# The order of VectorE's work where a mixture-of-experts stage starts: the third block's norm moves behind five other pieces

## The chip, the cores and the metric
The kernel runs on one core of a Trainium2 chip. The metric is the device time of one execution in microseconds (us). Runs of the kernel before the change were timed three times, and one more execution was profiled.

## What is computed
One decoder layer on x of shape (2, 1024, 256) in float32: a Mamba-2 style recurrent mixer with a small memory, added to x; cross attention of 16 heads to a context of 154 tokens, added; and a feed-forward stage with 8 experts, each token going to the one expert with the largest logit. Only the last part and its start matter here:

```python
x = x + _L0_attn_ref(_layernorm(x), ...)
x = x + _L0_xattn_ref(_layernorm(x), ctx_1024, mask, ...)
x = x + _L0_ffn_ref(_layernorm(x), Wr, br, W1, b1, W2, b2)

logits = xf @ Wr.T + br
expert_idx = jnp.argmax(logits, axis=-1)
h = relu(einsum('td,efd->etf', xf, W1) + b1[:, None, :])
y = einsum('etf,edf->etd', h, W2) + b2[:, None, :]
out = y[expert_idx, arange(tokens)]
```

## The kernel before
The 2048 tokens are 16 tiles of 128 (`NT` = 16). Each engine has its own program, written out by hand, and takes it in order; semaphores tie the programs together. There is no planner.

Cross attention runs tile by tile. For each finished tile GpSimd adds the heads (`add_heads`, L624), SyncE stores the rows to DRAM (L475), VectorE takes the sums of the layer norm (`row_stats`, L1484, `center`, L1505 and L1511), TensorE turns the centered tile (`turn_tokens`, L2245), ScalarE copies it out (`keep_tokens`, L1015), TensorE computes its 8 logits (`route`, L2253) and VectorE keeps them (`keep_logits`, L1516).

Tokens are then sorted by expert into 23 blocks of 128 rows (`NB` = 23), one expert to a block. The first five blocks (`NA` = 5) hold tokens of the first 12 tiles only, so they can start while the last four tiles are still being routed; the rest is placed when all 16 are known. The prologue of the expert stage is therefore interleaved with the last two tiles.

For a block n the work is:
- GpSimd gathers its rows from DRAM into `xs`, part of `xres` (`fetch`, L646), four blocks ahead.
- VectorE norms them into `x3n`, which the profile names featT (`norm_rows(n)`, L1701); it waits for the gather.
- TensorE turns them (`turn_rows(n, p)`, L2330), VectorE copies the turned rows into `xsT`, part of ybuf (`keep_xs(n, p)`, L1695).
- VectorE and ScalarE each stage one half of the expert's W1 (`stage_up(n)`, L1718; L1060). The expert's number is read from memory into a register by the engine's queue first (`value_load`), at L1705, L1715 and L1721 on VectorE.
- TensorE computes `up(n, p)`, 32 matmuls of 128x128 (L2340); it waits for `xsT_ready` and for both staged halves.
- VectorE does bias and relu of the first half of the hidden values (`relu_half(n)`, L1711), ScalarE of the second (L1053).
- TensorE computes `down(n, p)`, 16 matmuls (L2351). The first of them waits for all loads of W2 too (`w2_loaded`, L2389), of which the last two are issued by SyncE at L468.
- VectorE adds bias and residual (`finish(n)`, L1725 and L1735), GpSimd scatters the rows to the output (L653).

In `finish(n)` VectorE also copies the turned rows of block n + 2 and norms block n + 3. TensorE's order at the start of the stage is

```python
turn_rows(0, 0); keep_busy(3, 4); up(0, 0); turn_rows(1, 1)
turn_tokens(NT - 2)
up(1, 1); route(NT - 2); turn_rows(2, 0); turn_tokens(NT - 1)
pe.wait_ge(S("w2_loaded"), 16 * 2 * NE)
down(0, 0, False); route(NT - 1); step(1, 1, False)
```

where `keep_busy` issues matmuls whose result nobody reads (L1842). ScalarE's order there is relu of block 0, staging for block 2, the square root of the last four tiles' variances (L1019, with a table load ahead of it), relu of block 1.

Of the kernel before, what the change touches and what calls it, by code (L numbers as in the profile page):

```python
# [75 lines left out]
def build(nc, a, out):  # L76
# [3 lines left out]
    with ExitStack() as ctx:  # L80
# [1010 lines left out]
        def _(dve):  # L1091
# [4 lines left out]
            def row_stats(q):  # L1096
                dve.wait_ge(S(f"x_loaded{q}"), 16)
                for t in range(4 * q, 4 * q + 4):
                    dve.bn_stats(stats[:, t, :], xres[:, t, :]).then_inc(S("bn_done"), 1)
# [20 lines left out]
            def norm_rows(tiles):  # L1120
                for t in tiles:
                    if t >= XG and t % 2 == 0:
                        dve.wait_ge(S("xn_turned"), (t - XG) // 2 + 1)
                    dve.tensor_scalar(xn[:, t % XG, :], xres[:, t, :], nrm[:, 5, t:t + 1], nrm[:, 3, t:t + 1],
                                      ALU.subtract, ALU.mult).then_inc(S("xn_ready"), 1)
# [377 lines left out]
            def center(t):  # L1503
                dve.wait_ge(S("bn_done"), 2 * NT + t + 1)
                i = dve.bn_aggr(mv[:, t, :], stats[:, t, :]).then_inc(S("ln_agg"), 1)  # L1505
                dve.wait_ge(S("ln_agg"), 2 * NT + t + 1)
                if t in (TA - 1, NT - 1):
                    dve.sem_inc(dve_once, reached("ln3_var_1" if t < TA else "ln3_var_2"))
                if t >= 2:
                    dve.wait_ge(S("x3_turned"), t - 1)  # L1510
                dve.tensor_scalar(xc[t % 2], xres[:, t, :], mv[:, t, 0:1], None, ALU.subtract).then_inc(S("x3_ready"), 1)  # L1511

            def keep_logits(t):
                dve.wait_ge(S("route_mm"), t + 1)
                dve.wait_ge(S("hT_ready"), min(t + 6, NT - 2))
                dve.tensor_copy(route_raw[:, t, :], bank[7][:, 0:NE]).then_inc(S("logits_ready"), 1)  # L1516
# [15 lines left out]
            def row_rstd3(part, r):  # L1532
                dve.wait_ge(act_once, at(f"ln3_sd_{part}"))
                dve.reciprocal(mv[:, r, 1], nrm[:, 0, r]).then_inc(dve_once, reached(f"ln3_rstd_{part}"))
                dve.wait_ge(dve_once, at(f"ln3_rstd_{part}"))

            def find_experts(part, r, lg, best):
                n, ht = r.stop - r.start, hot[:, r, :]
                dve.wait_ge(S("logits_ready"), r.stop)
                link(dve.tensor_tensor(lg, route_raw[:, r, :], along(mv[:, r, 1], NE), ALU.mult))  # L1540
                link(dve.tensor_tensor(lg, lg, across(br_row, n), ALU.add))
                link(dve.tensor_reduce(best, lg, AX, ALU.max))
                link(dve.tensor_tensor(ht, lg, along(best, NE), ALU.is_equal))
                link(dve.tensor_tensor(ht, ht, across(desc, n), ALU.mult))
                link(dve.tensor_reduce(best, ht, AX, ALU.max))
                dve.tensor_tensor(ht, across(desc, n), along(best, NE), ALU.is_equal).then_inc(dve_once, reached(f"hot_ready_{part}"))
                dve.wait_ge(dve_once, at(f"hot_ready_{part}"))
# [103 lines left out]
            def sum_tiles_2():  # L1651
                for t in range(TA, NT):
                    i = dve.tensor_tensor(sum_b[:, PADS + t, :], sum_b[:, PADS + t - 1, :], hot[:, t, :], ALU.add)
                    if t < NT - 1:
                        link(i)
                i.then_inc(dve_once, reached("prefix_ready_2"))
# [26 lines left out]
            def find_rows_2():  # L1683
                late = slice(NA, NB)
                dve.wait_ge(pe_once, at("found_mm_2"))
                link(dve.tensor_reduce(found[:, late], bank[7][:, FOUND_AT:FOUND_AT + 2 * NZB].rearrange("p (a n) -> p n a", a=2), AX, ALU.add))
                link(dve.tensor_scalar(nowhere[:, late], found[:, late], 0.0, float(NOWHERE), ALU.is_equal, ALU.mult))
                dve.tensor_scalar(take_i[:, late], found[:, late], -1.0, 0.0, ALU.add, ALU.max).then_inc(S("route_step"), 1)
                links[0] += 1
                link(dve.scalar_tensor_tensor(put_i[:, late], found[:, late], -1.0, nowhere[:, late], ALU.add, ALU.add))  # L1690
                dve.sem_inc(dve_once, reached("rows_found_2"))

            def keep_xs(n, p):
                dve.wait_ge(S("xs_turned"), n + 1)
                dve.tensor_copy(xsT[:, p, :, :], bank[6][:, 0:D].rearrange("p (k n) -> p k n", k=KD)).then_inc(S("xsT_ready"), 1)  # L1695
# [8 lines left out]
            def relu_half(n):  # L1704
                e = dve.value_load(expert_i[0:1, n:n + 1], min_val=0, max_val=NE - 1)  # L1705
                p = n % 2
                dve.wait_ge(S("up_mm"), 2 * n + 1)
                if n >= 2:
                    dve.wait_ge(S("down_mm"), n - 1)
                for f in range(4):  # L1710
                    i = dve.tensor_scalar(hidT[:, p, f, :], bank[2 * p][:, f * P:(f + 1) * P], b1_cols[:, ds(e * NFF + f, 1)], 0.0, ALU.add, ALU.max)  # L1711
                i.then_inc(S("hT_half_a"), 1)

            def stage_up(n):
                e = dve.value_load(expert_i[0:1, n:n + 1], min_val=0, max_val=NE - 1)  # L1715
                if n >= 2:
                    dve.wait_ge(S("up_mm"), 2 * (n - 1))
                dve.tensor_copy(w1_now[0][n % 2], w1[:, ds(e, 1), 0, :].rearrange("p a f -> p (a f)")).then_inc(S("w1_now_a"), 1)  # L1718

            def finish(n):  # L1720
                e = dve.value_load(expert_i[0:1, n:n + 1], min_val=0, max_val=NE - 1)  # L1721
                p = n % 2
                if n >= 2:
                    dve.wait_ge(S(f"out_stored{p}"), 8 * (n - p))
                dve.tensor_tensor(yo[:, p, :], xs[:, n % XB, 0:D], b2_rows[:, ds(e, 1), :].rearrange("p a d -> p (a d)"), ALU.add  # L1725
                                  ).then_inc(S("yo_part"), 1)
                if n == NA - 2:
                    norm_rows(NA)
                if n + 2 < NB:
                    keep_xs(n + 2, p)  # L1730
                if n + 3 < NB and n != NA - 3:
                    norm_rows(n + 3)
                dve.wait_ge(S("yo_part"), n + 1)
                dve.wait_ge(S("down_mm"), n + 1)
                dve.tensor_tensor(yo[:, p, :], yo[:, p, :], bank[4 + p][:, 0:D], ALU.add).then_inc(S("yo_ready"), 1)  # L1735
# [9 lines left out]
            stage_up(1)  # L1745
            row_stats(NT - 2)
            center(NT - 2)
            norm_rows(2)
            row_stats(NT - 1)
            center(NT - 1)  # L1750
            keep_xs(1, 1)
            relu_half(0)
            stage_up(2)
            for n in range(NB):
                if n + 1 < NB:
                    relu_half(n + 1)
                if n == 0:
                    keep_logits(NT - 2)
                if n + 3 < NB:
                    stage_up(n + 3)  # L1760
                if n == 0:
                    dve.wait_ge(S("w2_loaded"), 16 * 2 * NE)
                finish(n)
                if n == 0:
                    keep_logits(NT - 1)
                    dve.wait_ge(S("x2_stored"), 16 * (NT - TA))
                    row_rstd3(2, slice(TA, NT))
                    find_experts(2, slice(TA, NT), logits_2, best_2)
                    sum_tiles_2()
                if n == 1:  # L1770
                    place_tokens_2()
                if n == 2:
                    find_rows_2()
# [675 lines left out]
```

## Time and profile before

| | us |
|---|---|
| median of 3 runs | 628.75 |
| the three runs | 627.77, 628.75, 629.45 |
| the profiled execution | 630.69 |
| its span, first to last instruction | 628.9 |
| busy in the span: TensorE matmul | 577.5 (92%) |
| VectorE | 403.2 (64%) |
| ScalarE | 328.3 (52%) |
| GpSimd | 171.6 (27%) |
| TensorE's granted clock, mean | 0.987 |

A busy share is an average over stages that differ, so the table says only that TensorE is occupied nearly throughout. In the profile PE is TensorE, PEld its weight loads, DVE VectorE, ACT ScalarE, POOL GpSimd, SP SyncE; a q behind a name is that engine's queue. Times in rows count from the start of the span. The expert stage runs from about 440 us to the end.

### The profile page before, as it was taken

How to read it: one execution, taken by the hardware profiler on the slowest of the kernel's cores; microseconds unless marked ns; L12 is line 12 of the kernel's file. 1: busy time of each engine (PE TensorE's matmuls, PEld its weight loads, DVE VectorE, ACT ScalarE, POOL GpSimd, SP SyncE). 2: the span in 40 equal slices, each digit the busy share in tenths (PEclk: the TensorE clock that was granted, in tenths of full speed). 3: DMA queues.
4: the chain of work that ended last, by engine and by line, in shares of the span. 5: the costliest groups of instructions: out<-in, count | busy, mean ns of one | idle time of the engine just before them, and what ended most of it. 6: DMA issues, size and time to landing. Idle time of an engine off the chain costs nothing.

```text
span 628.9 us, 14105 instructions
## 1 busy us (share of the span) xinstructions
PE 577.5 (92%) x4830; PEld 456.8 (73%) x4831; DVE 403.2 (64%) x997; ACT 328.3 (52%) x711; POOL 171.6 (27%) x190
## 2 busy tenths in 40 slices
PE   7999998989988899887999999998799999999995
PEld 5444456767766465554888888888788999999994
DVE  4985798999998772466455655577656444444441
ACT  3887995778686412356665566565222222332220
POOL 0300016776864300741000000001312233222221
PEclk9999999999999799999999999999899999999999
DMA  8100125646551931007100000042601101111100
GB/s 256 50 1 0 29 89 163 193 146 197 156 156 36 359 155 68 3 1 232 47 11 18 19 19 10 19 153 78 184 18 36 35 29 37 32 37 33 29 16 0
DMA packets 47294, 49.53 MB, mean 79 GB/s; under 512 B 7623, under 2 KB 41643, under 8 KB 47243
## 3 DMA queue, kind: packets, MB, share of 16 engines
q1 hardware_dynamic: 41882, 43.65, 21.6%
q0 software_dynamic: 2208, 5.14, 2.9%
q8 instruction: 31, 0.51, 0.3%
q10 hardware_dynamic: 3152, 0.07, 0.3%
q14 instruction: 21, 0.16, 0.1%
HBM read 39.24 MB, written 5.26 MB: 71 GB/s over the span
## 4 chain that ended last, share of the span: by engine, by line
PE 61%; DVE 20%; issue 7%; ACT 5%; POOL 2%; DMA 2%; DVEq 1%; POOLq 0%; ACTq 0%
PE banks L2340 12%; PE banks L2351 12%; PE banks L1808 7%; DVE arena L1257 4%; PE banks L2191 4%; DVE arena L1233 3%; PE banks L2216 3%; PE banks L2223 2%; PE banks L2236 2%; DVE arena L1182 2%; PE banks L2103 2%; PE banks L2232 2%; PE banks L2092 2%; DVE ybuf L1474 2%; DVE arena L1243 1%
## 5 line engine op out<-in xcount | busy, mean ns | idle before, releaser
L1053 ACT ACTIVATE prob_b<-banks,gate_w 128x128 f32<-128x128 f32 x92 | 26.2, 368 | 116.0 <-PE banks L2340 115.8
L2340 PE MATMUL banks<-ybuf 128*128 128x128 f32 x560 | 80.3, 278 | 4.4 <-DVE ybuf L1695 4.4
L2351 PE MATMUL banks<-arena,prob_b 128*128 x368 | 83.2, 380 | 0.9 <-issue 0.9
L2340 PEld LDWEIGHTS banks<-ybuf 128*128 128x128 f32 x560 | 72.9, 194 | 5.8 <-DVE ybuf L1695 5.0
L2351 PEld LDWEIGHTS banks<-arena,prob_b 128*128 128x128 f32 x368 | 68.3, 190 | 9.3 <-issue 1.1
L1808 PE MATMUL banks<-featT,ybuf 128*128 128x512 f32 x160 | 70.2, 594 | 1.1 <-ACT featT L692 1.1
L1808 PEld LDWEIGHTS banks<-featT,ybuf 128*128 128x128 f32 x160 | 29.8, 190 | 36.6 <-issue 35.0
L1182 DVE SCALAR_TENSOR_TENSOR arena<-arena,conv_w 128x512 f32<-128x512 f32 x72 | 48.9, 748 | 11.3 <-ACT arena L706 11.3
L1474 DVE TENSOR_REDUCE ybuf<-banks 128x12 f32<-128x1848 f32 (+1 forms) x32 | 46.1, 1441 | 15.6 <-PE banks L2191 15.6
L653 POOL DMA_INDIRECT out<-featT,dts x23 | 23.1, 1004 | 120.2 <-DVE featT L1735 119.9
L624 POOL TENSOR_TENSOR xres<-xres,ybuf 128x256 f32 (+1 forms) x16 | 12.6, 786 | 129.2 <-DVE ybuf L1494 129.1
L1711 DVE TENSOR_SCALAR prob_b<-banks,gate_w 128x128 f32<-128x128 f32 x92 | 26.0, 345 | 28.5 <-PE banks L2340 27.5
L506 POOL TENSOR_TENSOR arena<-arena 128x1024 f32<-128x1024 f32 x16 | 37.9, 2370 | 19.2 <-DVE arena L1226 11.4
L739 ACT ACTIVATE arena<-arena,dts 128x128 f32<-128x128 f32 x112 | 34.3, 388 | 6.6 <-DMA arena<-cum_rows 5.6
L2340 PE MATMUL banks<-ybuf,w_out 128*128 128x128 f32 x176 | 35.0, 282 | 0.0
L990 ACT ACTIVATE prob_b<-banks 122x2048 f32<-122x2048 f32 x16 | 30.0, 1877 | 7.5 <-PE banks L2216 7.5
L1923 PEld LDWEIGHTS banks<-w_out,arena 128*128 128x128 f32 x128 | 23.4, 190 | 12.0 <-DVE arena L1264 7.6
L1923 PE MATMUL banks<-w_out,arena 128*128 128x256 f32 x128 | 30.9, 384 | 1.0 <-DVE arena L1264 1.0
L646 POOL DMA_INDIRECT xres<-x_rows,dts x23 | 23.8, 1036 | 25.3 <-issue 15.0
L2191 PE MATMUL banks<-arena 32*128 32x154 f32 x512 | 25.9, 314 | 4.3 <-DVE ybuf L1474 1.1
L1480 DVE TENSOR_TENSOR arena<-arena,banks 128x512 f32<-128x512 f32 x16 | 11.0, 688 | 28.7 <-PE banks L2204 28.7
L1735 DVE TENSOR_TENSOR featT<-featT,banks 128x256 f32<-128x256 f32 x23 | 9.7, 421 | 29.6 <-PE banks L2351 29.6
(404 smaller groups left out, 1246.4 us busy)
## 6 DMA issues: line engine op xcount, KB each, us to landing
arena<-cum_rows SPq DMA_DIRECT2D x16, 512.0 KB, 4.6
arena<-W1T SPq DMA_DIRECT2D x8, 1024.0 KB, 11.5
arena<-W2T SPq DMA_DIRECT2D x8, 1024.0 KB, 8.8
arena<-arena SPq DMA_DIRECT2D x16, 320.0 KB, 3.2
featT<-ecum_rows SPq DMA_DIRECT2D x30, 128.0 KB, 3.0
xres<-x SPq DMA_DIRECT2D x4, 512.0 KB, 10.9
x_rows<-xres SPq DMA_DIRECT2D x16, 128.0 KB, 2.3
ybuf<-attn_in_wT SPq DMA_DIRECT2D x1, 1288.0 KB, 7.1
```

The lines of the kernel that those rows point to most:

```text
L506: pool.tensor_tensor(lmat[:, p, :, :], lmat[:, p, :, :], gmat[:, p, :].unsqueeze(1).broadcast_to([P, H, P]), ALU.mult).then_inc(S("m_ready ...
L739: i = act.activation(lmat[:, p, h, :], cum_all[:, p, h, :], ACT.Relu, bias=cum[:, ds(t * H + h, 1)], scale=-1.0)
L990: act.activation(prob_m[0:KM, :, :, :].rearrange("p h g n -> p h (g n)"), quad[0:KM, :, :], ACT.Exp).then_inc(S("prob_m_ready"), 1)
L1053: i = act.activation(hidT[:, p, f, :], bank[2 * p + 1][:, (f - 4) * P:(f - 3) * P], ACT.Relu, bias=b1_cols[:, ds(e * NFF + f, 1)])
L1182: i = dve.scalar_tensor_tensor(acc, raws[j][:, g, k:k + BLK], conv_w[:, g, k:k + 1], acc, ALU.mult, ALU.add)
L1474: dve.tensor_reduce(for_part.rearrange("p g h -> p h g"), quad[:, :, 0:n * LK].rearrange("p h (g n) -> p h g n", g=n), AX, ALU.max).then_i ...
L1711: i = dve.tensor_scalar(hidT[:, p, f, :], bank[2 * p][:, f * P:(f + 1) * P], b1_cols[:, ds(e * NFF + f, 1)], 0.0, ALU.add, ALU.max)
L1808: m = pe.matmul(in_bank(kind, n)[:, :], w_in[:, k, f * P:(f + 1) * P], featT[:, k, blk * BLK:(blk + 1) * BLK], start=(k == 0), stop=(k == ...
L1923: m = pe.matmul(bank[7][:, 0:D], gated[:, p, k, :], w_out[:, k, :], start=(k == 0), stop=(k == NZ - 1))
L2191: m = pe.matmul(quad[:, h, i * LK:(i + 1) * LK], qT[r, t % 3, g0 + i, :], keys[r, t // TB, g0 + i, :], start=True, stop=True)
L2340: m = pe.matmul(bank[2 * p + half][:, f * P:(f + 1) * P], w1_now[k][p][:, (4 * half + f) * P:(4 * half + f + 1) * P], xsT[:, p, k, :], sta ...
L2351: m = pe.matmul(bank[4 + p][:, 0:D], hidT[:, p, f, :], w2_of[:, ds(e * NFF + f, 1), :].rearrange("p a n -> p (a n)"), start=(f == 0), stop ...
```

## The change
In VectorE's program, ahead of the loop over the blocks, the norm of block 2 moves from behind tile 14's centering to the end of the prologue. The relu of block 0 and the copy of block 1's turned rows move ahead of tile 15's sums and centering.

```diff
             row_stats(NT - 2)
             center(NT - 2)
-            norm_rows(2)
+            relu_half(0)
+            keep_xs(1, 1)
             row_stats(NT - 1)
             center(NT - 1)
-            keep_xs(1, 1)
-            relu_half(0)
             stage_up(2)
+            norm_rows(2)
             for n in range(NB):
                 if n + 1 < NB:
                     relu_half(n + 1)
```

## Rows read from the trace of the kernel before

**Rows 1.** The page: TensorE's granted clock in 40 slices of the span, in tenths.
```profile
PEclk9999999999999799999999999999899999999999
```

**Rows 2.** The chain in order of time, 438 to 480: start, length, what.
```profile
442.94 6.43 DMA xres<-x_rows,dts
...
457.83 0.85 issue
458.69 3.72 PE banks L2351 x16
```

**Rows 3.** VectorE's timeline: start, length, instruction, idle time before it and releaser.
```profile
446.56 0.35 DVE L1511 TENSOR_SCALAR prob_b<-xres,mv 128x256 f32<-128x256 f32 x1
449.40 0.41 DVE L1701 TENSOR_SCALAR featT<-xres 128x256 f32<-128x256 f32 x1 [2.48 <-DMA xres<-x_rows,dts]
...
450.52 0.35 DVE L1511 TENSOR_SCALAR dts<-xres,mv 128x256 f32<-128x256 f32 x1 [0.16 <-DVE mv L1505]
450.79 0.42 DVE L1695 COPY ybuf<-banks 128x256 f32<-128x256 f32 x1
451.33 1.13 DVE L1711 TENSOR_SCALAR prob_b<-banks,gate_w 128x128 f32<-128x128 f32 x4
452.50 0.69 DVE L1718 COPY ybuf<-arena 128x1024 f32 x1
...
457.11 0.17 DVE L1516 COPY dts<-banks 128x8 f32<-128x8 f32 x1 [1.85 <-PE banks L2253]
```

**Rows 4.** TensorE's timeline of the same stretch.
```profile
444.16 3.74 PE L2340 MATMUL banks<-ybuf 128*128 128x128 f32 x32
447.74 0.38 PE L2330 MATMUL banks<-ident,featT 128*128 128x128 f32 x2
...
451.26 0.49 PE L2340 MATMUL banks<-ybuf 128*128 128x128 f32 x2 [2.92 <-DVE ybuf L1695]
...
456.56 0.51 PE L2253 MATMUL banks<-gate_w,w_valT 128*128 128x8 f32 x4
...
457.42 0.41 PE L2245 MATMUL banks<-ident,dts 128*128 128x128 f32 x2
```

**Rows 5.** Stretches: length; PE, PEld, DVE, ACT, POOL busy; clock; DMA share, GB/s.
```profile
452.50:455.80 3.30, 3.30 (x19) 3.30 (x18) 1.91 (x5) 0.25 (x1) 0.00 (x0) 0.51 0.12 41
...
210.60:212.90 2.30, 0.08 (x2) 0.00 (x0) 2.30 (x2) 1.21 (x3) 2.24 (x4) 1.00 1.03 406
...
213.80:220.70 6.90, 6.90 (x31) 3.92 (x30) 6.83 (x27) 1.74 (x5) 0.50 (x5) 0.52 1.02 416
191.40:193.00 1.60, 0.12 (x2) 0.11 (x2) 1.51 (x4) 1.43 (x3) 1.52 (x3) 1.00 0.00 0
...
234.20:234.40 0.20, 0.20 (x4) 0.19 (x2) 0.20 (x3) 0.00 (x0) 0.00 (x0) 0.50 0.00 0
...
452.00:453.00 1.00, 1.00 (x9) 1.00 (x9) 0.96 (x3) 0.74 (x2) 0.00 (x0) 0.80 0.84 269
```

**Rows 6.** TensorE's timeline of a later block: its up projection and what follows.
```profile
494.72 3.73 PE L2340 MATMUL banks<-ybuf 128*128 128x128 f32 x32
...
498.29 0.38 PE L2330 MATMUL banks<-ident,featT 128*128 128x128 f32 x2
```

**Rows 7.** Queues: VectorE's loading of the expert's number, 440 to 480; TensorE's W2 wait.
```profile
L1705 DVEq TENSOR_LOAD <-gate_w x4: 302/309/419, 450.6 to 475.8; - x4
...
L2389 PEldq EVENT_SEMAPHORE  x1: 51/51/51, 457.6 to 457.6; - x1
```

**Rows 8.** ScalarE's timeline: the square root of the last tiles' variances.
```profile
452.45 0.30 ACT L1019 ACTIVATE nrm<-mv,eps_col 128x4 f32<-128x4 f32 x1
```

**Rows 9.** The last two loads of W2: issue, min/median/max ns and us to landing.
```profile
L468 SPq DMA_DIRECT2D arena<-W2T x2: 397/518/640, 443.2 to 443.7; - x2
...
DMA to landing us min/median/max: 7.1/8.6/10.0
```

**Rows 10.** TensorE's timeline ahead of the fall of the clock at 234.
```profile
232.11 0.30 PE L1992 MATMUL banks<-arena 128*128 128x1 bf16 x6 [0.49 <-DVE arena L1353]
```

## The prediction
> **What bounds the kernel now.** I read the page's clock row first, then the chain that ended last, in order of time, around the edited lines, then VectorE's and TensorE's own timelines there, and last the transfers. The page's clock row is below full in only two of the 40 slices [rows 1]; the second of them, the 29th, is 440 to 456 us, where the edited lines run. The chain in that stretch shows the reader one long foreign piece: 6.43 us of a transfer into xres, the gather of the third expert block's rows. Behind it the chain has short pieces of VectorE and then TensorE; later there is 0.85 us of issue ahead of the first down projection at 458.69 [rows 2]. From 458.69 on each engine's work hangs on another engine's and no longer on an early transfer.
>
> VectorE's timeline says why. It ends tile 14's centering at 446.91, and its next instruction is the third block's norm, which starts at 449.40 after 2.48 us idle, released by the gather. The engine takes its program in order, so tile 15's sums, the copy of the second block's turned rows (450.79) and the first block's relu (451.33) all stand behind that wait [rows 3]. On TensorE the second block's rows were turned at 447.74, done at 448.12; nothing is computed until `up(1, 1)` starts at 451.26, 2.92 us idle, released by that copy [rows 4]. The idle gap has a second price. From 452.5 to 455.8 the granted clock is 0.51, the lower of the two levels (1.2 GHz), after TensorE had done nothing from 448.34 to 451.26 [rows 5]. The same 32 matmuls of a later block take 3.57 us from their start to the next instruction's (494.72 to 498.29), these take 5.30 (451.26 to 456.56) [rows 4, 6].
>
> **The change, part by part.** No instruction is added or taken away and no transfer is issued at a moved place: only VectorE's order changes. The third block's norm goes behind relu(0), the copy, tile 15's sums and the first operand's staging for block 2.
>
> *relu(0) first.* Its input, the first half of `up(0, 0)`, was computed from 444.16 on, half of 3.57 us, so it is there by 446.0 [rows 4, 6]. Before the relu VectorE's queue loads the expert's number (0.30 us and the register work behind it). In the old order the relu started 0.81 us after the start of the centering ahead of it (451.33 less 450.52), the loading being the longer of the two ways, as the load starts at 450.6 [rows 3, 7]. I take the same: 446.56 + 0.81 = 447.37. Its bounds are 446.91, if the loading were hidden, and 447.72, if it began only when the centering ends.
>
> *The copy.* Relu to next instruction is 1.17 us (451.33 to 452.50), so it starts at 448.54; its turned rows are there since 448.12, so the relu ahead of it costs 0.4 us and not its whole length [rows 3, 4]. TensorE starts 0.47 us after the copy's start (450.79 to 451.26): 449.01. Gained on the gap: 451.26 less 449.01 = **2.25 us**; with the bounds of the relu's start, and a copy not before 448.2, it is 1.9 to 2.6.
>
> *Tile 15's sums, staging, norm.* In the old order norm and sums together took 1.39 us (449.40 to 450.79), staging takes 0.69. The copy ends at 448.96, so sums, staging and norm end at 448.96 + 1.39 + 0.69 = 451.04, and near 451.5 with a wait of some 0.5 us for the expert's number ahead of staging. The norm then waits for nothing, its gather landed at 449.37 (442.94 + 6.43); its reader is `turn_rows(2, 0)`, which comes behind the route matmuls and so not before 452.6, a cover of about 1.1 us. What the norm overran that by would be lost one to one. relu(1) follows at 451.5 and takes 1.17, done before the logits' copy is due at 453.1 [rows 2, 3]. ScalarE's square root still ends at 452.75, because its table load stands behind staging it does anyway; its relu of block 1 follows near 453.0, about when `up(1, 1)` has ended, and is read far later, by the second down projection [rows 8].
>
> *The clock.* A gap of 2.92 us becomes 448.34 to 449.01, 0.67 us. Pauses in this trace to compare: from 191.4 to 193.0 TensorE was busy for 0.12 of 1.6 us and the clock stayed at 1.00; from 210.6 to 212.9 it was busy for 0.08 of 2.3 us, and the clock was at 0.52 over 213.8 to 220.7 [rows 5]. 0.67 us is well below the pause that passed, so I take `up(1, 1)` at full clock: 5.30 less 3.57 = **1.73 us**. The bounds are 0 and 1.73. The Trainium skill (TensorE: Matmul & The Clock Gate, Part 1: The HAM clock gate (the "warmup" mystery)) says that the gate looks at the engine's recent activity in windows that don't start with the kernel, so the same pause can be answered in one execution and pass in another. By it the 1.73 is what this execution lost and other executions may lose more or less; the trace, one execution, can't show that, but two falls behind pauses of over 2 us agree with the cause.
>
> *What comes next.* The route matmuls start at 449.01 + 3.57 = 452.58; the logits' copy 0.55 later (456.56 to 457.11) at 453.13, tile 15's turning 0.31 later (to 457.42) at 453.44, the first down projection 1.27 later (to 458.69) at 454.71 [rows 2, 3, 4, 6]. But `down(0, 0)` also waits for every load of W2. The second of the last two is issued at 443.7 and needs 10.0 us: 453.7 [rows 9]. In the old order TensorE's queue passed that wait at 457.6 and the matmuls came 1.1 us later [rows 7]; so the bound of W2 is 453.7 + 1.1 = 454.8, a tenth later than the other. VectorE's `finish(0)` waits for the same loads, and would come there near 454.6, after they have landed. So the first down projection starts at 454.8 and not 458.69: 2.25 + 1.73 less 0.1 for W2 = **3.9 us**, and all that follows, relative to it, stays as it is.
>
> **The sum.** The profiled execution took 630.69 us with a span of 628.9; less 3.9 it is 626.8 and 625.0. It lies 1.94 us above the median of the three runs and above all of them, so I take the difference and not the level: 628.75 less 3.9 = 624.85, about 624.9.
>
> **The rivals.**
> *The clock falls at the next pause.* Between the end of `up(1, 1)` and the first down projection there remain the narrow route matmuls, turnings and a wait of 0.85 us, in all some 2.2 us with little work (452.6 to 454.8), and this is between the pause that passed and the one that didn't. For it: the trace has a third fall, 0.50 at 234.2, and ahead of it no long pause at all but six matmuls of one column, 0.49 us idle before them, and more narrow ones [rows 5, 10]. Against it: the same stretch took 2.1 us in the old order (456.56 to 458.69), and the 16 matmuls behind it went through in 3.72 us, which is full clock [rows 2]. A fall there takes 1.7 us from the down projection, as it did from `up(1, 1)`: 3.9 less 1.7 = 2.2, so 626.6 us. [...]
> *The clock falls in `up(1, 1)` anyway.* Then something other than the gap lowers it and 2.25 us are left: 626.5. Against it: the two largest falls follow pauses of over 2 us [rows 5].
> *W2 becomes the wait.* The slack of four microseconds that the loads had is none now: every microsecond that they land later than 453.7 is a microsecond of the gain, half of one gives 625.4, and from 457.6 on nothing is gained. For it: the transfer engines are still at a share of 0.84 over 452 to 453, so that the last bytes have just gone out [rows 5]. Against it: both loads are issued by 443.7, ahead of all moved work, and none of that issues a transfer.
> *The other side: the clock falls at the next pause and stays low.* Each microsecond of TensorE's work at the lower clock costs about half of one. The longest low stretch of this trace is 6.9 us at 0.52 (213.8 to 220.7) [rows 5]; one like it behind the first down projection costs 3.4 and leaves 0.5. From 7.8 us on the kernel is slower than before, from 11.6 us on by more than 0.3%: 630.7. Against it: in the dense matmuls of the expert blocks the low clock ended after 3.3 us [rows 5].
> *The order wasn't the cause.* If TensorE had to wait for something else near 451 too, nothing would move: 628.75. Against it: the trace names the copy as the releaser, and TensorE follows it by the same 0.47 us as elsewhere.
>
> **How the numbers follow.** A change of 0.3% (1.9 us) is about what a measurement of this kernel tells from none. Chances: the forecast 0.69, clock at the next pause 0.14, clock anyway 0.05, W2 late 0.06 (mostly by less than a microsecond), clock low for long 0.02, no effect 0.04. Faster by over 0.3% means below 626.86: all of the first, most of the clock cases at 626.5 to 626.6 (noise takes a third of them), and the small W2 case, in all 0.86; same 0.11; slower 0.03. The three runs spread by 1.7 us, so the likeliest case alone reaches from 623.9 to 625.8; with the clock cases above and, below, executions in which the old kernel lost more to the clock, the range is 623.6 to 627.0.
>
> **What the changed profile would show.** VectorE without idle time from the gather; relu(0) near 447.4, copy near 448.5, `up(1, 1)` near 449.0 with a mean of matmuls as in later blocks and the 29th slice's clock at full; the first down projection at 454.8, and the rest shifted as a block. It goes wrong if the number's loading takes longer ahead of relu(0), if the clock row shows a new low after 453, or if TensorE stands waiting for W2 beyond 454.

## The result

The changed kernel takes 624.52 us, median of 22 runs; beside it the kernel before took 627.19 us, also of 22. The ratio is 0.996, with a 95% interval of 0.9943 to 0.9978: 2.5 us faster, between 1.4 and 3.6. The time itself, 624.5, is where the forecast had it (624.9), but partly because the kernel before came out 1.6 us below the 628.75 of its first three runs. The gain forecast was 3.9 us, just outside that interval.

The first thing to see is that the profile of the changed kernel shows all of the 3.9 and more. Its span is 624.0 us, 4.9 less, of which 0.9 us lie ahead of the edited lines (`up(0, 0)` starts at 443.29 and not 444.16). TensorE's timeline of the stretch, which answers to [rows 4]:

```profile
443.29 3.74 PE L2340 MATMUL banks<-ybuf 128*128 128x128 f32 x32
...
447.95 0.49 PE L2340 MATMUL banks<-ybuf 128*128 128x128 f32 x2 [0.49 <-DVE ybuf L1695]
...
451.63 0.51 PE L2253 MATMUL banks<-gate_w,w_valT 128*128 128x8 f32 x4
...
452.48 0.41 PE L2245 MATMUL banks<-ident,dts 128*128 128x128 f32 x2
```

The 2.92 us of idle time are 0.49. From `up(1, 1)` to the route matmuls it is 3.68 us instead of 5.30. Counted from the start of `up(0, 0)`, the first down projection comes at +10.49 and not at +14.53.

VectorE's timeline, against [rows 3]:

```profile
445.68 0.35 DVE L1511 TENSOR_SCALAR prob_b<-xres,mv 128x256 f32<-128x256 f32 x1
446.44 1.13 DVE L1711 TENSOR_SCALAR prob_b<-banks,gate_w 128x128 f32<-128x128 f32 x4 [0.41 <-issue]
447.48 0.41 DVE L1695 COPY ybuf<-banks 128x256 f32<-128x256 f32 x1
...
449.57 0.69 DVE L1718 COPY ybuf<-arena 128x1024 f32 x1 [0.60 <-issue]
450.18 0.41 DVE L1701 TENSOR_SCALAR featT<-xres 128x256 f32<-128x256 f32 x1
450.50 1.21 DVE L1711 TENSOR_SCALAR prob_b<-banks,gate_w 128x128 f32<-128x128 f32 x4
452.17 0.17 DVE L1516 COPY dts<-banks 128x8 f32<-128x8 f32 x1 [0.46 <-PE banks L2253]
```

Nothing waits for the gather any more. The relu starts 0.76 us after the centering's start (forecast 0.81), the copy 1.04 us after the relu's start (forecast 1.17), and the norm, now at 450.18, is long done when its rows are turned.

Two stretches, one for `up(1, 1)` and one for the first down projection, with the columns of [rows 5]:

```profile
447.95:451.63 3.68, 3.68 (x33) 3.68 (x34) 2.88 (x9) 3.44 (x7) 0.00 (x0) 1.00 1.09 356
453.78:457.33 3.55, 3.55 (x16) 3.14 (x17) 1.00 (x3) 0.54 (x2) 0.00 (x0) 1.00 0.00 0
```

Both are at full clock (2.4 GHz), in the first the transfer engines still bring W2. The last loads of W2, against [rows 9]:

```profile
L468 SPq DMA_DIRECT2D arena<-W2T x2: 398/520/643, 442.4 to 442.8; - x2
...
DMA to landing us min/median/max: 7.0/8.4/9.9
```

The later one lands at 442.8 + 9.9 = 452.7, that is 9.4 us after the start of `up(0, 0)`, while the turning ahead of the down projection starts at 452.48. So one profile against one profile gives 4.04 us for these lines, and the timed kernels differ by 2.5. The experiments look for what happened to the difference.

### The profile page after: what moved, and what is told of

It is laid out like the page before. It is cut to its first block, busy times and chain, and to the rows that moved or that the text cites. A ratio compares the mean times of both kernels' runs of the same rounds, so it can differ in the third digit from the quotient of the medians.

```text
span 624.0 us, 14105 instructions
## 1 busy us (share of the span) xinstructions
PE 577.9 (93%) x4830; PEld 457.4 (73%) x4831; DVE 401.4 (64%) x997; ACT 328.4 (53%) x711; POOL 172.4 (28%) x190
## 4 chain that ended last, share of the span: by engine, by line
PE 65%; DVE 18%; issue 7%; ACT 7%; DVEq 1%; POOL 1%; ACTq 0%; POOLq 0%
PE banks L2351 12%; PE banks L2340 12%; PE banks L1808 7%; DVE arena L1257 4%; PE banks L2191 4%; DVE arena L1233 3%; PE banks L2092 3%; PE banks L2216 3%; PE banks L2223 2%; PE banks L2236 2%; PE banks L2103 2%; PE banks L2232 2%; PE banks L1842 2%; DVE ybuf L1474 2%; DVE arena L1243 1%
```

## The experiments

Each variant has, beside the times, one profile. To compare executions that reach the stage at different times I count from the start of `up(0, 0)` throughout. "Rest" below is the time from the route matmuls behind the first down projection to the end of the span.

### The changed kernel again, and only its norm moved

> The changed kernel itself, for comparison beside the others. In the one profile the first down projection came 4.0 us sooner counted from the start of up(0, 0): 2.44 us of gap and 1.6 us of clock. The timed difference was 0.4%, 2.5 to 2.7 us. Theory A (the gap is gained in every execution, the clock only in those in which it had fallen there, and falls elsewhere come and go): 2.4 to 3.5 us faster than before, and a part of the spread of the times goes with each run's mean clock. Theory B (the new order pays the clock back at the pause ahead of the first down projection in many executions): 1.5 to 2.7 us faster, with a lower mean clock than an order whose pause is filled.

Measured: 625.4 us against 627.7, ratio 0.994 (0.9911 to 0.9969). The profile: `up(1, 1)` at +4.67, first down projection at +10.45, up and down at full clock.

In the second one tile 15's sums stay ahead of the copy and the relu. Its edit, against the kernel before:

```diff
             center(NT - 2)
-            norm_rows(2)
             row_stats(NT - 1)
             center(NT - 1)
             keep_xs(1, 1)
             relu_half(0)
             stage_up(2)
+            norm_rows(2)
```

> Only the norm of block 2 is moved to the end of the prologue; tile 15's sums stay ahead of the copy and the relu. Theory: the sums take 1.0 to 1.3 us in VectorE's idle time and the copy starts 0 to 0.2 us later or earlier than in the changed kernel; the same time as the changed kernel within 0.3 us, so that the norm's place is all of the change. Rival (the relu and copy ahead of the sums matter): slower than the changed kernel by 0.5 us or more.

Measured: 626.29 us, ratio 0.9972 (0.9937 to 1.0006), which by itself can be told neither from the changed kernel's nor, as the interval reaches 1.0006, from the kernel before. The profile is what decides here. In it `up(1, 1)` starts at +4.47, 0.2 us sooner than in the changed kernel, since the sums fit into the time in which TensorE still turns block 1's rows. So the norm's place gives all that this change gives TensorE's gap; the other two moves give nothing here, and tile 15's turning too is 0.2 us sooner without them (+9.01, against +9.19 to +9.21). But the down projection came at +10.87, later than the changed kernel's. The chain says why:

```profile
441.92 10.08 DMA arena<-W2T
...
452.00 1.28 issue
```

Here W2 landed at 452.00, which is +9.60, and the down projection stands 1.28 us behind it. The new order has brought it to where W2 can bound it. In this profile it comes 1.86 us behind the turning of tile 15; with W2 long landed, in the profiles of the old order, it is 1.11 to 1.27, so W2 costs 0.6 to 0.75 us here. In the three profiles of the changed kernel it is 1.11 to 1.30, which is no cost that can be told from none, though W2 lands at +9.1 to +9.4 there, just as the turning starts. Its slack is used up.

### Does the clock's fall belong to the old gap?

> The kernel before with 18 matmuls whose result nobody reads in TensorE's gap behind tile 14's turning. The gap stays (up(1, 1) still waits for VectorE's copy), only the clock's cause goes. Theory A: if the fall in up(1, 1) belongs to most executions of the kernel before, 1.2 to 1.7 us faster; if to half of them, 0.8; the profile shows clock 1.00 in up(1, 1) and up to 3.6 us instead of 5.3 from its start to the route matmuls. Rival (the low clock there has another cause than the gap): no change, clock still 0.5.

```diff
             turn_tokens(NT - 2)
...
+            keep_busy(3, 18)
             up(1, 1)
```

Measured: 628.01 us, ratio 0.9995 (0.9967 to 1.0022). I had counted one instruction for each filler matmul; the profile has two, and so the filler outlasted the gap:

```profile
450.26 4.18 PE L1842 MATMUL banks<-ident,ones 128*128 128x128 f32 x36
```

`up(1, 1)` started at +8.03 instead of about +6.9. It ran at full clock, but the experiment is spoilt by the 1 us of filler. Once more with half:

> The kernel before with 9 calls of the filler in TensorE's gap; 18 calls were 36 instructions and took 4.18 us, so 9 take 2.1 us and end before VectorE's copy. Now up(1, 1) starts as in the kernel before. If the fall of the clock there belongs to most executions: 1.2 to 1.7 us faster than before and a mean clock higher by 0.0027. If to some of them: 0.2 to 0.8 us faster. If fillers only move the fall: no change.

Measured: 628.35 us against 627.47, ratio 1.0027 (0.9995 to 1.0059). This time the filler ended in time, and in this execution `up(1, 1)` ran at full clock, the down projection at +12.29:

```profile
446.96 2.17 PE L1842 MATMUL banks<-ident,ones 128*128 128x128 f32 x18
449.60 0.49 PE L2340 MATMUL banks<-ybuf 128*128 128x128 f32 x2 [0.46 <-DVE ybuf L1695]
453.27 0.51 PE L2253 MATMUL banks<-gate_w,w_valT 128*128 128x8 f32 x4
```

Yet the kernel is not faster, and my expectation for "most executions" (1.2 to 1.7 us faster) is outside the interval. Of "some of them" (0.2 to 0.8 faster) only the low end lies inside it, and "no change", which I had put down to fillers that only move the fall, fits. The one profile shows no fall moved to a later place in this stretch, but one execution can't exclude it. So the timing speaks against 1.73 us of clock in the typical execution of the kernel before, and doesn't prove it. That left the question whether the fall is there in each execution. Two more profiled executions of the kernel before:

> The kernel before once more, for one thing: is the clock low in up(1, 1), 5.3 us to the route matmuls, or full, 3.7 us? In two executions with the old gap it was low in one and full in the other. If the fall belongs to all executions of this kernel, it is low here; if it depends on the execution, it is low in some of the looks.

> The kernel before, another look with the same question: up(1, 1) at 5.3 us or at 3.7 us.

TensorE's timeline of the first:

```profile
450.40 3.74 PE L2340 MATMUL banks<-ybuf 128*128 128x128 f32 x32
...
457.09 0.49 PE L2340 MATMUL banks<-ybuf 128*128 128x128 f32 x2 [2.52 <-DVE ybuf L1695]
...
460.77 0.51 PE L2253 MATMUL banks<-gate_w,w_valT 128*128 128x8 f32 x4
```

and of the second:

```profile
439.00 3.74 PE L2340 MATMUL banks<-ybuf 128*128 128x128 f32 x32
...
445.89 0.49 PE L2340 MATMUL banks<-ybuf 128*128 128x128 f32 x2 [2.71 <-DVE ybuf L1695]
...
451.19 0.51 PE L2253 MATMUL banks<-gate_w,w_valT 128*128 128x8 f32 x4
```

After 2.52 us idle the 32 matmuls took 3.68 us, after 2.71 us idle 5.30. The granted clock of the two over `up(1, 1)`, and for the second over its low part:

```profile
457.09:460.77 3.68, 3.68 (x33) 3.68 (x34) 3.04 (x9) 1.86 (x3) 0.00 (x0) 1.00 0.50 164
```

```profile
445.89:451.19 5.30, 5.30 (x32) 5.30 (x33) 3.04 (x9) 1.68 (x3) 0.00 (x0) 0.68 0.38 122
447.20:450.60 3.40, 3.40 (x19) 3.40 (x17) 1.82 (x5) 0.38 (x2) 0.00 (x0) 0.51 0.17 54
```

The old order with one more transfer (described below; its line numbers are higher by 2) is a further case of the old gap, and 2.77 us idle were followed by 3.68 us at full clock:

```profile
452.81 0.49 PE L2342 MATMUL banks<-ybuf 128*128 128x128 f32 x2 [2.77 <-DVE ybuf L1697]
...
456.49 0.51 PE L2255 MATMUL banks<-gate_w,w_valT 128*128 128x8 f32 x4
```

With the profile that the prediction used, four executions had the old gap unfilled: two fell (2.92 and 2.71 us idle) and two did not (2.52 and 2.77). In the ten profiles in which the gap was shortened or filled, `up(1, 1)` never fell. That agrees with the gap as the cause, but two of four against none of ten is no proof: were the falls dealt out among the fourteen by chance, both would lie in those four about once in 15 times.

The first of the two executions also shows how little this place has to do with the spread of the times: it is the slowest that I profiled (634.7 us, mean clock 0.976), though `up(1, 1)` was at full clock, and it reached `up(0, 0)` at 450.40, 11.4 us after the other. From there to the route matmuls behind the first down projection it took 15.89 us, the other 17.71 and the first profile 18.08; the three profiles of the changed kernel took 14.04, 14.01 and 13.87. In the means that is 3.3 us less for the edited stretch alone.

### Does the fall come back at the pause ahead of the first down projection?

> The changed kernel with 8 such matmuls ahead of the first down projection, in the 0.89 us in which its expert's number is loaded. Theory A: within 0.3 us of the changed kernel, as the clock seldom falls at that pause. Theory B: 0.8 us or more faster than the changed kernel and a higher mean clock, because falls at that pause go. If the matmuls delay the down projection, the profile shows it later than 1.3 us behind tile 15's turning.

```diff
             turn_tokens(NT - 1)
+            keep_busy(5, 8)
             pe.wait_ge(S("head_o_ready"), NT)
```

Measured: 625.85 us, ratio 0.9965 (0.9934 to 0.9997). The same mistake: the 8 filler matmuls are 16 instructions and take 1.95 us and put the down projection to +11.24, 0.8 us too late. The timing says nothing against theory A, and the mean clock of its 12 runs (0.9892) is that of the changed kernel.

> The changed kernel, a third look. Does the first down projection run in 3.7 us (full clock), as in the two looks so far, or in 5.2 to 5.4, as in two variants whose pause ahead of it was longer? Up(1, 1) at full clock in any case.

Measured: 624.36 us. `up(1, 1)` at +4.67, the down projection at +10.32, both at full clock. So in none of the three profiles of the changed kernel did the clock fall here. Two variants with a longer pause did fall, the one with an added transfer (below) and this one. It is the changed kernel with the copy ahead of the relu:

```diff
-            relu_half(0)
             keep_xs(1, 1)
+            relu_half(0)
```

> The changed kernel with the copy of block 1's turned rows ahead of the relu of block 0. The copy no longer stands behind the relu: up(1, 1) starts 0.2 to 0.3 us sooner. If W2's landing bounds the first down projection, that gives nothing and the time is that of the changed kernel within 0.3 us, with the pause ahead of the down projection longer by as much; if it doesn't, 0.2 to 0.3 us faster, which the timing can hardly tell but the profile can.

Measured: 626.17 us, ratio 0.9978 (0.9948 to 1.0008). `up(1, 1)` starts 0.2 us sooner, at +4.47, as expected. But all the rest of VectorE's prologue moved back by the relu, since VectorE waits for the turned rows and does the relu only then. Its timeline and TensorE's:

```profile
452.62 1.22 DVE L1711 TENSOR_SCALAR prob_b<-banks,gate_w 128x128 f32<-128x128 f32 x4
453.75 0.15 DVE L1516 COPY dts<-banks 128x8 f32<-128x8 f32 x1
```

```profile
452.47 0.51 PE L2253 MATMUL banks<-gate_w,w_valT 128*128 128x8 f32 x4
454.05 0.41 PE L2245 MATMUL banks<-ident,dts 128*128 128x128 f32 x2 [0.80 <-DVE dts L1516]
455.32 5.40 PE L2351 MATMUL banks<-arena,prob_b 128*128 x16 [0.86 <-issue]
```

The relu of block 1 now ends after the route matmuls, so the logits' copy comes 1.28 us behind them and not 0.54, and the turning of tile 15 with it. The down projection is at +10.99, and 5.40 us long where it is 3.7: with 0.80 and 0.86 us of idle time ahead of it the clock fell. I had expected nothing of the kind; it was W2 that I looked at, and W2 had landed at 453.3, before the turning. So relu(0) in front of the copy, which looks like the wrong order for TensorE, is the right one by the profile: it costs the copy 0.2 us and spares the logits 0.7. The times don't tell the two orders apart (0.9978 here; 0.996 and 0.994 for the changed kernel).

### What W2's slack is worth

> The changed kernel with a third transfer of 1 MB behind the last two loads of W2 (from DRAM to DRAM, nobody reads it), and the first down projection waits for it too. The two real loads took 3 us apart, so the wait is met some 2.5 to 4 us later. Theory (the new order has used up the slack of W2): all of that delay goes into the time, so the kernel is 2.5 to 4 us slower than the changed kernel and at best level with the kernel before; the profile shows TensorE idle ahead of the first down projection, released by the transfer. Rival (there is slack left): no more than 0.5 us slower than the changed kernel.

> The kernel before with the same third transfer and the same wait. Theory: its first down projection comes 4 to 5 us behind the landing of W2, so the added delay of 2.5 to 4 us is swallowed, and only what the gather of block 2 is delayed by counts: 0 to 1 us slower than before. Rival (the transfer slows everything by itself, through memory or engines): slower by as much as the changed kernel with it.

```diff
                     for e in range(EARLY + 2, NE):
                         sp.dma_start(w2[:, e, :, :], a["W2T"][e].rearrange("(f p) d -> p f d", p=P)).then_inc(S("w2_loaded"), 16)
+                    sp.dma_start(spare[:, 0:256].rearrange("(f p) d -> p f d", p=P), a["W2T"][0].rearrange("(f p) d -> p f d", p=P)).then_inc(S("w2_loaded"), 16)
```

with one more load counted in both waits. Measured: new order 629.64 us, ratio 1.0031 to the kernel before (0.9997 to 1.0065); old order 630.73 us, 1.0023 (0.999 to 1.0056). The kernel before took 627.47 us beside them. The new order so lies 4 to 5 us above the changed kernel's 624.5 and 625.4, more than the 2.5 to 4 that I expected. The chain of the new one:

```profile
441.76 12.04 DMA spare<-W2T
453.80 1.12 issue
454.92 5.18 PE banks L2353 x16
```

and the same place in the old one, where the chain runs through the gather and VectorE up to tile 15's turning:

```profile
457.35 0.41 PE banks L2247 x2
457.76 1.12 issue
458.87 3.72 PE banks L2353 x16
```

In the new order the down projection moved from +10.45 to +13.36, 2.9 us, and ran at the low clock in this execution, which is another 1.5 (5.02 us to the route matmuls behind it, and not 3.55). In the old one it is at +13.00, where the execution without a fall had +12.34: 0.7 us. There too the transfer was the last wait: it landed at 457.8 (issued at 446.1, 11.7 us), and TensorE's queue passed the wait at 457.8, so that the down projection came 1.52 us behind the start of the turning and not 1.11; these 0.4 us are the transfer's, the rest is the later gather's. Transfer time that the old order mostly swallows goes into the new order in full. The mean clock, 0.986 in both sets of ten runs, carries some of both times; set to the kernel before's mean clock (as in the last section) the added transfer costs the new order 3.4 us and the old one 0.5, each with a standard error of about 0.35. With it the two orders can't be told apart: what the change gains is bounded by W2's landing and not only by VectorE. (W2's last load with a further one behind it is not a pure case: the clock's part of the loss came with the longer pause.)

### One step further

> The changed kernel with one more step: TensorE's queue loads block 0's expert number behind up(1, 1), and not behind the waits ahead of the first down projection. In the changed kernel the down projection starts 1.3 us behind tile 15's turning, 0.89 us of it idle with the load. Theory: the down projection then comes within 0.5 us of the turning or of W2's landing, whichever is later; the landing was at 452.7 and the turning over at 452.9, so 0.7 to 0.9 us faster than the changed kernel, and a shorter pause there, so that a fall of the clock is rarer. Rival (W2's landing bounds it and wanders): 0 to 0.4 us.

```diff
             up(1, 1)
+            e0 = pe.value_load(expert_i[0:1, 0:1], min_val=0, max_val=NE - 1)
             route(NT - 2)
...
-            down(0, 0, False)
+            down(0, 0, False, e0)
```

Measured: 625.29 us against 627.35, ratio 0.9947 (0.9917 to 0.9977). TensorE's timeline:

```profile
447.02 3.74 PE L2340 MATMUL banks<-ybuf 128*128 128x128 f32 x32
...
456.23 0.41 PE L2245 MATMUL banks<-ident,dts 128*128 128x128 f32 x2
456.62 3.72 PE L2352 MATMUL banks<-arena,prob_b 128*128 x16
```

The down projection comes 0.39 us behind the turning and not 1.1 to 1.3, at +9.60: 0.7 to 0.9 us sooner than in the changed kernel, as expected, and W2 landed at 456.2, just in time. The timing doesn't show it: the interval is 3.8 us wide and the ratio lies between the two of the changed kernel. At equal mean clock (last section) the 12 runs are at 625.0 us with a standard error of 0.34 and the changed kernel at 624.9 and 625.3, so the 0.8 us of the profile isn't confirmed.

## Why the prediction was right, and where its size was off

**The cause.** Right. The norm of block 2 waited for its gather with the copy behind it; without it TensorE's gap of 2.92 us is 0.49. Moving the norm alone is enough.

**The gap, 2.25 us.** It measured 2.44 in the pair of profiles (+7.10 to +4.66). In the other profiles of the kernel before `up(1, 1)` stood at +6.89 and +6.69, as the gather landed sooner, so that the gap is worth 2.0 to 2.4 us at this place, and 1.9 to 2.0 at the down projection, where the clock didn't fall (+12.34, against +10.32 to +10.49). The relu is ready earlier and shorter than I took it, 0.18 us in sum; TensorE follows the copy by 0.47 us, as forecast (447.48 to 447.95).

**The clock, 1.73 us.** This is the term that was mis-sized. In the pair of profiles it measured 1.62. But I took it for each execution because it was in the one that I had, and let a smaller one in only where the clock falls in the new order too. Two of four executions with the old gap had it. (The page's clock row, with which I began, is a coarse view for this: its 9 stands for 90% and more, and the fall to 0.50 at 234.2 doesn't show in it.) The mean granted clock that each timed run reports doesn't contradict that, and can't confirm it: a fall of 3.3 us to half is 0.5 x 3.3 / 624 = 0.0026 of it; the kernel before has 0.9888 in 84 runs (standard error 0.0005), the changed kernel 0.9893 in 22 runs (0.0008) and 0.9897 in 11 (0.0011). That is a rise of 0.2 to 0.35 of one fall, with an error of about 0.4, which holds none as well as a half. With half of 1.6 us and 2.0 to 2.4 of gap the gain is 2.8 to 3.2 us; 2.5 (1.4 to 3.6) is measured here, and 3.8 with its interval of 1.9 to 5.6 in the second comparison. The filled old order speaks for a still smaller share of the clock. How often it falls, and so how the 2.5 us divide between gap and clock, stays open.

**W2, 0.1 us.** Right as a bound, and its size wanders: from nothing to 0.75 us in the profiles of this order and of the norm alone, as the last load lands from +9.1 to +9.6.

**All that follows stays as it is.** Right to 0.1 us: the rest of the span is 166.66 us in the first profile and 166.63 to 166.72 in the thirteen others, whichever the order. Nothing is given back later.

**The rivals.** A fall at the next pause did not occur in three profiles of the changed kernel, but did in two of the three with idle time added ahead of it and no filler in it, at 1.5 to 1.7 us as priced; in that of the norm alone (0.6 us longer) it did not. It is near. A clock low in `up(1, 1)` anyway, no effect and a long low clock were not seen. That the low clock there is worth less, because the kernel before often doesn't have it, was not among the rivals and had no chance of its own; it was only in the sentence on other executions.

**The level.** 628.75 was the median of three runs and 627.2 to 627.7 that of larger sets. The agreement of 624.5 with 624.9 owes 1.6 us to that.

## What to carry to other kernels

Put an instruction that waits for a transfer behind all work of its engine that is ready, when its own reader comes later; here one line moved did all of it for TensorE's gap. A low clock seen in one profile is a cost with a chance and not a cost: price it in full only if several executions show it. Before you count a shortened wait as gain, look at which other wait of the same instruction had slack only because of it, and how much is left.

## What was not expected of the hardware

The same pause of TensorE was answered differently in different executions: after 2.52 and 2.77 us idle the clock stayed at 1.00, after 2.71 it went to 0.51 for some 3.4 us; and ahead of the first down projection it fell behind idle times of 0.80 and 0.86 us with a turning between them, and not behind one of 1.46 us. Most of the spread of the times goes with the mean clock: the changed kernel took 621.6 us at a mean clock of 0.996 and 628.7 at 0.980, and over all the runs timed here 0.01 of mean clock goes with 4.5 us (correlation -0.91, each kernel about its own mean). The profiles say where it arises: ahead of the expert stage. `up(0, 0)` started anywhere from 439.00 (granted clock 1.00 up to there) to 450.40 (0.97), while the rest of the span behind the edited stretch was the same to 0.1 us in all fourteen. Taken at equal mean clock in that way, the changed kernel is 2.8 us (22 runs) and 2.4 us (11 runs) below the kernel before, each with a standard error of about 0.2. That is a fit and not an experiment; it is close to the gap alone, which is what it should leave if the fit takes out the clock's share.
